# Two stages of a graph network without loops, and ScalarE's gate scaling moved ahead of the message copies

## What was changed

In the node stage and the feed-forward stage the hardware loops are gone on every engine: each step is written out, with constant addresses and constant semaphore values. In the first edge stage ScalarE does the two scaling instructions of a tile (`scaled_gates`) ahead of the two copies of the message (`after` of unit A) where both follow each other; the instructions themselves are the same.

```diff
@@ nodes
-            for k in range(-1, 3):
-                step(k, k, 0)
-            with run.Fori(0, LOOPS) as i:
-                for b in range(XB):
-                    step(i * XB + (3 + b), 3 + b, i)
-            for k in range(FULL, S + 1):
+            for k in range(-1, S + 1):
                 step(k, k, 0)
@@ nodes, VectorE
-                    if isinstance(k, int):
-                        t = Tick(dve, vec, 0, 0, before + sum(ticks(n) for n in range(-1, k)))
-                    else:
-                        t = Tick(dve, vec, k - 3, CHAIN + 3 * NG, before + sum(ticks(n) for n in range(-1, 3)))
+                    t = Tick(dve, vec, 0, 0, before + sum(ticks(n) for n in range(-1, k)))
@@ edges, ScalarE
-                        after(at[kind], j, kind, at)
                         if layer == 0 and "B" in kinds and kind == kinds[-1]:
-                            scaled_gates(at["B"], j)
+                            if kind == "B":
+                                after(at[kind], j, kind, at)
+                                scaled_gates(at["B"], j)
+                            else:
+                                scaled_gates(at["B"], j)
+                                after(at[kind], j, kind, at)
+                        else:
+                            after(at[kind], j, kind, at)
@@ feed
-            for k in range(-1, FIRST):
-                step(k, k, 0)
-            with run.Fori(0, LOOPS) as i:
-                for b in range(YB):
-                    step(i * YB + (FIRST + b), FIRST + b, i)
-            for k in range(FULL, S + 4):
+            for k in range(-1, S + 4):
                 step(k, k, 0)
@@ feed, VectorE
-                    if isinstance(k, int):
-                        t = Tick(dve, vec, 0, 0, before + sum(ticks(n) for n in range(-1, k)))
-                    else:
-                        t = Tick(dve, vec, k - FIRST, chain.TICKS + 2 + 2 * R, before + sum(ticks(n) for n in range(-1, FIRST)))
+                    t = Tick(dve, vec, 0, 0, before + sum(ticks(n) for n in range(-1, k)))
```

More of the change, by code:

```diff
@@ L425, in nodes @@
         xs, x1s, gs = grp(io["x"]), grp(io["x1"]), grp(io["g"])
-        LOOPS = (S - 5) // XB
-        FULL = 3 + XB * LOOPS
         def steps(run, step):
-            for k in range(-1, 3):
-                step(k, k, 0)
-            with run.Fori(0, LOOPS) as i:
-                for b in range(XB):
-                    step(i * XB + (3 + b), 3 + b, i)
-            for k in range(FULL, S + 1):
+            for k in range(-1, S + 1):
                 step(k, k, 0)
@@ L1707, in feed @@
         UNITS = 2 * S
-        FIRST = 4
-        LOOPS = (S - 2 - FIRST) // YB
-        FULL = FIRST + YB * LOOPS
         def steps(run, step):
-            for k in range(-1, FIRST):
-                step(k, k, 0)
-            with run.Fori(0, LOOPS) as i:
-                for b in range(YB):
-                    step(i * YB + (FIRST + b), FIRST + b, i)
-            for k in range(FULL, S + 4):
+            for k in range(-1, S + 4):
                 step(k, k, 0)
```

## The computation

```python
# nodes: all rows of x are normalized, rectified, and normalized again by scalars and vectors
h = jnp.maximum(_layernorm(x, axis=-1), 0.0)
s_n, v_n = _equiv_layernorm(h[:, :64], h[:, 64:].reshape(n, 32, 3), gamma_s, beta_s, gamma_v)

# first edge stage: for every edge
msg_s, msg_v = (s_n @ Ws_src)[src] + (s_n @ Ws_dst)[dst], ...           # unit A
w1 = rbf @ W_rbf
m1_s, m1_v = _cg_tp(msg_s, msg_v, y0, y1, *split(w1))                   # products, outer products, cross products
a = leaky(m1_s @ W_alpha);  val_s = m1_s @ Ws_val                       # unit B
val_v = einsum(m1_v, Wv_val) * sigmoid(val_s @ Wg)[..., None]
val_s = sigmoid(val_s)
m2_s, m2_v = _cg_tp(val_s, val_v, y0, y1, w2_ss, ...)                   # needs the gates times y0
hs, hv = m2_s @ Ws_vlin, einsum(m2_v, Wv_vlin)                          # unit C
# softmax over the edges of a node, weighted sum into the nodes; the second layer is alike

# feed-forward, for every node
x = node_input + aggregated
s2, v2 = _eq_ln(x, ln2_w0, ln2_b0, ln2_w1)
fs, fv = s2 @ f1_ws + f1_bs, einsum(v2, f1_wv)
out = x + merge(silu(fs[:, :128]) @ f2_ws + f2_bs, einsum(fv * sigmoid(fs[:, 128:]), f2_wv))
```

## The kernel as it stood

| | |
|---|---|
| median of three runs | 3546.0 us (3539.87 to 3549.02) |
| the profiled execution | 3532.82 us, span in the trace 3531.2 us |
| TensorE, VectorE, ScalarE, GpSimd busy, whole span | 72%, 86%, 61%, 44% |
| mean granted TensorE clock | 0.937 of full |
| 560 to 1130 us (first edge stage): TensorE, VectorE, ScalarE busy | 555.85, 522.68, 381.74 of 570 us, clock 1.00 |
| 40 to 380 us (nodes): VectorE, ScalarE busy, DMA share | 311.01, 268.55 of 340 us, 0.70 |
| 2840 to 3440 us (feed-forward): TensorE, VectorE, ScalarE busy | 563.36, 512.64, 498.21 of 600 us, clock 0.98 |

### Its profile

The page is one execution under the profiler, slowest core; times in us unless marked ns, Lnnn a source line. Parts: engine busy times, 40 slices in busy tenths (PEclk is TensorE's granted clock), DMA queues, the critical chain, the costliest instruction groups (busy, mean ns, idle before and its releaser), DMA issues. The chain is left out here.

```text
span 3531.2 us, 86507 instructions
## 1 busy us (share of the span) xinstructions
PE 2545.0 (72%) x16926; PEld 2197.2 (62%) x16926; DVE 3028.8 (86%) x15269; ACT 2161.8 (61%) x6676; POOL 1536.8 (44%) x1308
## 2 busy tenths in 40 slices
PE   1000499999999588884776777777377569999998
PEld 0000499999999577763666666666266547777776
DVE  7889799999999888886998899988888778888886
ACT  3878566666666344443665566656144378888885
POOL 1434555555555188884444444443177601111111
PEclk9999999999999799996989899999688789999999
DMA  4777422222222055551111111111154466666663
GB/s 181 299 278 290 149 82 87 88 81 88 81 88 86 16 68 69 69 68 42 46 46 47 46 47 45 45 45 36 64 163 161 128 180 141 145 146 144 146 137 53
DMA packets 156441, 372.49 MB, mean 105 GB/s; under 512 B 42298, under 2 KB 85338, under 8 KB 145552
## 3 DMA queue, kind: packets, MB, share of 16 engines
q1 hardware_dynamic: 66640, 249.49, 20.3%
q0 software_dynamic: 89664, 121.73, 18.6%
HBM read 210.91 MB, written 167.15 MB: 107 GB/s over the span
## 5 line engine op out<-in xcount | busy, mean ns | idle before, releaser
L943 PE MATMUL e_tp<-weights_all,e_normed 128*128 128x128 f32 x1176 | 211.6, 292 | 519.2 <-DMA e_normed<-table_g,dst 372.4
L996 ACT COPY e_turned<-e_tp 128x384 f32<-128x384 f32 x980 | 466.7, 476 | 57.0 <-PE e_tp L943 56.1
L943 PEld LDWEIGHTS e_tp<-weights_all,e_normed 128*128 128x128 f32 x1176 | 154.1, 154 | 548.9 <-issue 413.8
L1514 POOL DMA_INDIRECT out<-a_rows,row x196 | 310.8, 1586 | 133.3 <-ACT a_rows L1590 108.3
L916 POOL DMA_INDIRECT e_rows<-out,src x196 | 199.1, 1016 | 380.6 <-ACT e_u L1033 325.6
L1771 POOL DMA_DIRECT2D out<-f_o x98 | 83.5, 852 | 626.2 <-DVE f_o L1826 617.2
L916 POOL DMA_INDIRECT e_normed<-table_g,src x196 | 203.5, 1038 | 305.2 <-PE e_tp L943 281.5
L1590 ACT COPY a_rows<-a_out 128x160 f32<-128x160 f32 x394 | 115.7, 294 | 343.0 <-DMA out<-a_rows,row 182.3
L1546 PE MATMUL a_out<-weights_l,a_turned 128*128 128x160 f32 x788 | 208.9, 350 | 126.6 <-ACT a_turned L1585 124.4
L955 PE MATMUL e_mm<-weights_l,e_turned 128*128 128x160 f32 x784 | 193.2, 330 | 123.9 <-ACT e_turned L996 122.2
L1122 DVE TENSOR_TENSOR e_parts_a<-e_mm,edge_y 128x288 f32<-128x288 f32 x392 | 179.1, 457 | 109.7 <-ACT e_msg L1005 71.1
(11 more groups left out here) (314 smaller groups left out, 9888.2 us busy)
## 6 DMA issues: line engine op xcount, KB each, us to landing
n_x<-in_x SPq DMA_DIRECT2D x28, 1120.0 KB, 7.7
out<-n_x SPq DMA_DIRECT2D x28, 1120.0 KB, 4.3
table_g<-n_g SPq DMA_DIRECT2D x28, 1120.0 KB, 4.9
table_agg<-e_fill SPq DMA_DIRECT2D x49, 640.0 KB
q_x<-out SPq DMA_DIRECT2D x49, 640.0 KB
f_x<-out SPq DMA_DIRECT2D x49, 640.0 KB, 3.9
f_agg<-table_agg SPq DMA_DIRECT2D x49, 640.0 KB, 5.4
out<-f_o POOLq DMA_DIRECT2D x98, 320.0 KB
```

The source lines that it names most:

```text
L943: last = nc.tensor.transpose(tp[:, slot, c * P:(c + 1) * P], src[:, c * P:(c + 1) * P], w["ident"])
L996: nc.scalar.copy(turned[:, KINDS.index(kind), j % RING], tp[:, slot, 0:3 * P]).then_inc(tp_moved, 1)
L1514: dma = nc.gpsimd.indirect_dma_start(table, to, rows[:, i % EG], None, bounds_check=bound, oob_is_err=False, compute_op=ALU.add)
```

## Timing with the edit

Faster: a run takes 3.4% less time than it did.

The changed kernel takes 3421.24 us (3419.29 to 3425.31, four runs) against 3542.93 us of the kernel before measured with it: a ratio of 0.966, 95% interval 0.9635 to 0.9686, or 122 us less. The prediction had 86 us less, 3460 us, within 3425 to 3505: the direction is right, the gain is larger, and the time lies 4 us under the range.

What follows compares the result with a forecast made beforehand. It took TensorE and VectorE, both waiting for ScalarE, to bound the first edge stage and VectorE the node stage. Gains of 50 + 21 + 15 = 86 us gave 3460 us, 8 times in 10 within 3425 to 3505 us.

Steps and rivals of the forecast that it cites:

- The term of 50 us: First edge stage: scalings first start the turned tile's copy about 0.45 us earlier; 65 us of TensorE waiting, counted as 50.
- The node term: Node stage: VectorE's idle time at four loop passes, read as the jump back, goes without the loop: 21 us.
- The feed-forward term: Feed-forward stage: same idle time at six loop passes, 17.1 us, with TensorE stalling at the same places; counted as 15.
- The rival that was priced at 3676 us: Node and feed-forward stages: straight code pays about 2.8 us fetching at each of 49 + 28 steps, 216 us; slower 0.03.

## Review

### Why the time came out lower than predicted

Measured 3421 us against a forecast of 3460 us: each stage gained for the cause that the forecast named, but every term was too small, and in the feed-forward stage a second cause was missing.

**The largest part, 61 of 122 us, is the place of two instructions on ScalarE.** In the first edge stage TensorE's weight load stood idle for about 0.33 us a tile, in front of the multiplication of unit B (the second of a tile's three), because ScalarE copied that unit's turned tile only after two message copies and two scalings. The rows of the multiplications themselves show much less idle time at this place, 14.2 us from 560 to 1130 us or 0.10 us a tile:

```profile
L962 PE MATMUL e_o<-weights_l,e_turned 128*128 128x160 f32 x288 | 77.3, 350 | 14.2
```

What the stage gained is 0.32 us at each of the 192 tiles whose order changed, so it was the weight load's wait that told the price. The scalings need nothing from TensorE's running work; set ahead of the message copies they run while ScalarE waits for TensorE anyway, and the copy comes about 0.45 us earlier relative to the first message copy. With that order alone, and the loops as before, the kernel took 3480.7 us against 3541.5, and the edge stage 700.7 us against 760.7. That it is the copy that counted, and not the gates that VectorE gets sooner, is shown by a kernel that put the copy ahead of the scalings at three of four tiles: gates came later than ever, and the stage still fell to 711.8 us, by 0.35 us for each of the 141 tiles that were changed.

**The term of 50 us for that was mis-sized.** The forecast found 65 us of waiting and took off 15 for waits that would be left and for VectorE, which had only 0.31 us per tile to give. VectorE's row accounts for 4 of the 15 (0.31 us at 196 tiles is 61 us); no row stood behind the other 11. Measured were 60.6 us, and TensorE ended without idle time: 500.00 us busy in a window of 500 us. Nor were VectorE's 0.31 us a bound: the kernel with the copy ahead of the scalings gained 0.35 us for each changed tile. The wait of 0.33 us taken whole, at the 192 tiles, is 63 us.

**The node term, 21 us, was nearly right: 24.6 us.** The pauses with nothing to wait for, 3.0 and 2.4 us at each jump back, made four steps 16.3 us long in place of 10.65; that is 22.6 us. The remaining 2.0 us are steps that run 0.1 to 0.5 us longer in the loop, which the forecast didn't look for. A loop of twice the body, with one jump in place of four, gained 16.8 us of the 24.6, so the pause belongs to the jump and not to a number of instructions; the one that was left made a step of 15.82 us. The Trainium skill, page "Runtime: NRT & Kernel Launch", section "Instruction fetch mechanics", says that code streams ahead only in sequence and that a taken branch whose target is outside the two pages held has to fetch it first. The trace fits this: straight code shows no pauses, while the loops of these stages do, at 252 VectorE instructions a pass in the node stage; the first edge stage's loop, 72 a pass (18 a tile), shows none on VectorE. The profile also counts DMA packets of a kind that it calls instruction, read here as code. In the kernel before, the node loop has 18 of them in three passes (131 to 277 us), the first edge stage 3 in 570 us; the third line is the first pause, 124.70 to 127.69 us:

```profile
q14 instruction: 18, 0.15, 0.3%
q14 instruction: 3, 0.02, 0.0%
q14 instruction: 1, 0.01, 0.7%
```

Each of the fourteen pauses, eight in the node stage and six in the feed-forward stage, holds exactly one such packet. Straight code brings in such packets too (19 from 100 to 340 us after the change) and doesn't pause. So the pauses go with code being brought in at the jump; which engine a packet is for, the profile doesn't say.

**The feed-forward term, 15 us, is the one that failed: 28.2 us, because the forecast counted the jumps and not the looped steps.** The six steps with a jump are together 15.9 us longer than straight ones (12.92 us each), which is what was forecast. Of the other 12.3 us, 1.8 us are one step of 14.75 us behind the first jump: TensorE had waited 2.10 us for VectorE, its granted clock then fell to the lower of its two levels for a part of the stretch (0.61 from 2963.33 to 2967.64 us), and two products that take 1.02 to 1.10 us in the other steps of the loop took 2.04; behind the other five jumps they took 1.10. The remaining 10.5 us are spread over the rest of the loop: most looped steps took 13.1 to 13.4 us. The rows for that were there. Waits of VectorE in the kernel before, 2840 to 3440 us:

```profile
DVE f_o L1826 <- DVE f_y L1788: 11.0, 41, 0.3
DVE f_norm L1805 <- DVE f_r L210: 9.7, 42, 0.2
...
DVE f_stats L1793 <- DVE f_norm L1808: 6.6, 42, 0.2
```

VectorE waits here for itself, 41 or 42 times, and the loop has 7 x 6 = 42 looped steps; the rows are absent after the change, where the same semaphores are compared with constants. In the loop those values had to be worked out from the loop's register; that this is what takes the time, and not another part of a looped step, fits the count but was not isolated. The three rows sum to 27.3 us, more than the 10.5 us of longer steps, so only a part of these waits reached the pace of the stage. TensorE, its busiest engine, waited for VectorE at the six jumps and at 35 other multiplications from 2900 to 3440 us, and not once from 2817 to 3330 us without the loop:

```profile
PE f_pG L1889 <- DVE f_f L1818: 13.0, 6, 2.6
PE f_pO L1906 <- DVE f_o L1826: 10.3, 35, 0.5
```

In the kernel with loop bodies of twice the length VectorE's waits for itself stood again (34 times each of the first two from 2890 to 3400 us; it has 36 looped steps), and nearly all its looped steps stayed at 13.1 to 13.4 us. That kernel also shows that halving the number of jumps is no cure in itself: its two jumps cost 10.9 us together, not a third of the 15.9 us of six. Its trace shows what was added: TensorE itself stood idle at the two jumps, 3.76 and 3.14 us, without a releaser, and its granted clock was lower behind them (0.59 and 0.67 in the next 5.9 and 5.2 us), where the work up to its first output multiplication took about 2.4 and 1.7 us longer than the usual 3.45 us; that is 11.0 us in all. A second queue of instruction packets, q8, was busy as well: 24 packets from 2960 to 3360 us, where the shorter loop had none.

**The rival that was priced at 3676 us, straight code that pauses at every step to be fetched, did not occur.** The feed-forward steps are 12.91 to 12.93 us apart, all of them after the fifth, and with the loops alone taken out the kernel took 3486.3 us against 3541.5, with the edge stage unchanged (761.4 us).

**The range.** The two parts add up: ratios of 0.9832 and 0.9845 alone give 0.968, and the whole change 0.966. What the terms missed, 10.6 + 3.6 + 13.2 us and 2.2 us at the node stage's end, makes 29.6 us, of which the rest of the kernel gave 4.0 us back. The traced execution of the kernel before was about 10 us quicker than its median, and the forecast set out from 3546 us, 3 us more than was measured next to the change; with these the sum is the 39 us by which the forecast missed. Two of the three terms were put below what their rows gave (50 for 65 and 15 for 17.1 us), and the range's lower end, 3425 us, left no room for all terms being too low together.

### What to carry to other kernels

On an engine that works in order, look for the instruction that waits for another engine, and ask which later instructions need nothing from that wait: they belong ahead of it, whenever something that a third engine waits for stands behind them. Read a loop's cost from two kinds of rows: idle time without a releaser, as often as the loop jumps back, and short waits of an engine for itself, as often as the loop has steps. Price recovered idle time by the wait itself, in the weight load's rows too where TensorE is concerned, without a discount that no row supports. And when a loop can't be written out whole, time the longer body before trusting it: the jumps left over can cost more.

### What was not expected of the hardware

Doubling the feed-forward loop's body made a jump dearer: the step with it took 17.5 and 19.2 us against 15.1 to 15.9 us with the shorter body, so a third of the jumps kept two thirds of their cost (10.9 of 15.9 us). In the longer body TensorE paused at the jump as well as VectorE, and its granted clock fell behind the pause. In the node stage, where TensorE has no work, the one jump left cost no more than before (a step of 15.8 against 16.3 us). And a semaphore wait of VectorE on its own last instruction left 0.16 to 0.27 us of idle time in the feed-forward stage's loop and none in straight code; in the loop the value comes from a register, in straight code it is a constant, and whether that is the reason was not isolated.
